# Row maxima of a unit's second chunk by column halves, and the empty-row fallback moved from flags on VectorE to a small term on TensorE

## The chip, the cores and the metric

The kernel runs on one core of one Trainium2 chip. The metric is the device time of one execution in microseconds; the median of the runs of a kernel stands for it.

## The reference

A graph attention layer over 8192 items and 8192 entities with 64 features, in float32. The adjacency matrix `adj` is an 8192 x 8192 int32 matrix of zeros and ones, about one in a thousand set.

```
scores = (x @ W @ a1)[:, None] + (ent @ W @ a2)[None, :]
e = where(scores > 0, scores, 0.2 * scores)
e = where(adj > 0, e, -9e15)
attention = softmax(e, axis=1)
h = attention @ ent + x
out = layernorm(x + elu(h))
```

A row of `adj` without any entry gets a softmax of equal values, so its attention output is the mean of all entities. This is the case that the second half of the change is about.

## The kernel before

The work is cut into 16 units. A step s (8 of them) holds 1024 rows, eight row blocks of 128; a unit u = 2s + side is one step against one half of the entities (4096 columns, 32 tiles of 128). The adjacency of a unit comes as two chunks of 2048 columns, each an 8-block buffer `marks` (three buffers rotate). GpSimd (POOL) issues the loads of a chunk as four transfers: column half 0 or 1, row blocks 0 to 3 or 4 to 7. The loads of chunk g wait on `masked` until TensorE has read the same column half of chunk g-3.

In a unit the engines do this, each in an order written out by hand:

- VectorE (DVE) prepares the marks of unit u+1 while unit u is computed. `clean` turns the adjacency into small bf16 marks (L475), two row blocks by 1024 columns at a time. `maximum` (L484) takes the largest v over the marked entries of one row block, as one custom instruction over 1024 or 2048 columns. `guard` (L516 to L528) turns the maxima into the softmax shift of the unit and writes `shift_diag`. DVE also writes six of a unit's 32 score tiles into the single buffer `dve_ps` (`write`, L562), for tiles 2, 13, 17, 21, 25 and 29; these are called write 0 to write 5. Write i of a unit waits until ScalarE has read the tile before it in that buffer. Between them DVE runs the epilogue of the step before: in a unit with side 0 `join` (L586 to L596) and `add_first` (L604 to L612), in one with side 1 `read_first`, `elu_and_mean`, `variance` and `normalise`.
- ScalarE (ACT) writes the other 26 score tiles into two `act_ps` buffers (`relu`, L375), one tile ahead of their exponentials, and does the exponentials of all 32 tiles (L385, and L388 for the tiles of `dve_ps`) into a ring `probs`.
- TensorE (PE) adds the marks times the shift to each score tile by 32 small matmuls (`turn_marks`, L787, called masks here), and multiplies the exponentials with the entities (`weighted`, L802) and with ones for the row sums (`counted`, L814). One call of either is a piece; a unit has 48 of them, shared out by `pieces_by` over the steps t. At step t PE first issues the mask of tile t+1, or of tile t+2 when that is a tile of `dve_ps`, and then its pieces. PE takes everything in order, so a mask that waits for a write of DVE holds back all that follows.
- At steps 5 to 8 of a unit PE also turns the sums of the unit before into `dve_ps` (`turn`, L834 and L836, four times), after DVE's `clear_den` has set the denominator columns to 0.0. DVE reads them in `read_first` or `join`, and only then may write 1 follow.

In DVE's order of a unit, `a` is the first and `b` the second chunk of the next unit. In both chunks row blocks 0 to 3 are maximised by column halves (1024 wide, after each half is cleaned) and row blocks 4 to 7 over all 2048 columns, once both halves are cleaned. For chunk b the order is: write 2; clean half 0; maxima of blocks 0 to 3 in half 0; (`normalise`); write 3; clean blocks 0 to 3 of half 1; maxima of blocks 0 to 3 in half 1; write 4; clean blocks 4 to 7 of half 1; full maxima of blocks 4 and 5; write 5; full maxima of blocks 6 and 7; guard; write 0 of the next unit.

For rows with no entry, `join` sets a flag where the row's sum is zero (L590), adds it to the sum (L591), and `add_first` adds flag times mean of all entities (L607, L609).

Of the kernel before, what the change touches and what calls it, by code (L numbers as in the profile page):

```python
# [5 lines left out]
def gat_resnorm_kernel(  # L6
# [31 lines left out]
    H = 2  # L38
# [55 lines left out]
    with ctx:  # L94
# [51 lines left out]
        e_b = sb("e_b", [P, NB, 1], fp32)  # L146
        e_flag = sb("e_flag", [P, NB, 1], fp32)
        e_rstd = sb("e_rstd", [P, NB, 1], fp32)
# [69 lines left out]
        NGUARD = 7  # L218
        NEPI, EPI_W, EPI_Y, EPI_LOW, EPI_X, EPI_VAR = 23, 7, 8, 14, 16, 22

# [3 lines left out]
        PIECES = UC * NB  # L224
        MAXES = 24
        assert MAXES == UC * (HN * 2 + HN)

# [191 lines left out]
        def _(dve):  # L419
# [76 lines left out]
            def passes_before(g):  # L496
                return PIECES + (g - UC) * (MAXES // UC)
# [83 lines left out]
            def join(s):  # L581
# [11 lines left out]
                chained(nc.vector.tensor_tensor(wr[:, :, :, 0], weight[:, :, :],  # L593
                                                e_a[:, :, :].rearrange("p b o -> p o b").broadcast_to([P, H, NB]), ALU.mult),
                        epi_step, n + 7)
                nc.vector.tensor_tensor(halves(y_a[:, :, :]), turned_h, halves(rows_of(wr[:, 1, :, :])), ALU.mult)\  # L596
                    .then_inc(epi_step, 1)

            def add_first(s):

                n = s * NEPI
                if s:
                    dve.wait_ge(out_stored, s * 16)
                chained(nc.vector.tensor_tensor(h_first[:, :, :], h_first[:, :, :], rows_of(wr[:, 0, :, :]), ALU.mult),  # L604
                        epi_step, n + 9)
                chained(nc.vector.tensor_tensor(y_a[:, :, :], y_a[:, :, :], h_first[:, :, :], ALU.add), epi_step, n + 10)  # L606
# [4 lines left out]
                chained(nc.vector.tensor_tensor(y_a[:, :, :], y_a[:, :, :], x_now[:, :, :], ALU.add), epi_step, n + 13)  # L611
                nc.vector.tensor_scalar(y_b[:, :, :], y_a[:, :, :], 0.0, None, ALU.min).then_inc(epi_step, 1)  # L612

            def elu_and_mean(s):

                n = s * NEPI
                dve.wait_ge(elu_exp, s + 1)
                chained(nc.vector.scalar_tensor_tensor(out=y_c[:, :, :], in0=y_a[:, :, :], scalar=0.0, in1=y_c[:, :, :],
                                                       op0=ALU.max, op1=ALU.add), epi_step, n + 15)
                chained(nc.vector.scalar_tensor_tensor(out=y_a[:, :, :], in0=y_c[:, :, :], scalar=-1.0, in1=x_now[:, :, :],  # L620
                                                       op0=ALU.add, op1=ALU.add), epi_step, n + 16)
                chained(nc.vector.tensor_reduce(e_a[:, :, 0], y_a[:, :, :], AX.X, ALU.add), epi_step, n + 17)
# [20 lines left out]
            def period(u):  # L643
# [54 lines left out]
            for n in range(PIECES):  # L698
# [25 lines left out]
        def _(pe):  # L724
# [157 lines left out]
```

## Time and profile before

| | |
|---|---|
| median of 3 runs | 1141.36 us |
| lowest and highest run | 1141.18 and 1149.14 us |
| the profiled execution, its time | 1149.66 us |
| its span, first to last instruction | 1147.9 us |
| mean granted TensorE clock | 0.969 |
| from write 0 of one unit to that of the next | 64 to 68 us |

The profiled execution is 8.3 us above the median, near the highest run. All rows come from it. Times in the rows are microseconds from the start of the span, so they say where in the 16 units an instruction lies: the unit that is looked at most, unit 4, runs from 334.1 to 399.1 and unit 5 from 399.1 to 467.0, each counted from DVE's `shift_diag` for it.

### The profile page before, as it was taken

The page shows a single profiled execution, that of the slowest core. Times are in us where ns is not written, and L with a number is a line of the kernel's source. Part 1 is how long each engine was busy: PE and PEld are TensorE (multiplying, and loading weights), DVE is VectorE, ACT ScalarE, POOL GpSimd, SP SyncE. Part 2 cuts the span into 40 slices and gives each one's busy share as a digit, 9 for nine tenths or more (in the row PEclk, how much of TensorE's full clock was granted, in tenths as well). Part 3 has the DMA queues.
Part 4 walks back from the last instruction along what each step waited for, and adds up shares of the span by engine and source line. Part 5 has one row for each costly group of instructions (what it writes and reads, how often), then busy time and mean ns, then how long its engine had stood idle before and what let it go on. Part 6 is the DMA issues. An engine that isn't in the chain of part 4 may idle for free.

```text
span 1147.9 us, 49251 instructions
## 1 busy us (share of the span) xinstructions
PE 988.1 (86%) x22888; PEld 492.9 (43%) x22888; DVE 1026.9 (89%) x1503; ACT 1025.3 (89%) x989; POOL 128.8 (11%) x151
## 2 busy tenths in 40 slices
PE   3328989899999989989998999899898989989993
PEld 2113444444444445546444445444454444445441
DVE  7979988999999998999998999999989999999224
ACT  3469999999999999999989999999999999899992
POOL 3001101110111012101110112111011111110000
PEclk8659999999999999999999999999999999999997
DMA  9996788668786788678678778877697677873000
GB/s 217 223 188 103 130 147 141 113 121 148 136 166 116 142 140 162 112 144 142 116 154 149 127 125 158 151 120 133 122 184 129 117 130 140 158 123 65 3 21 10
DMA packets 77917, 150.01 MB, mean 131 GB/s; under 512 B 10960, under 2 KB 11024, under 8 KB 77584
## 3 DMA queue, kind: packets, MB, share of 16 engines
q0 software_dynamic: 65536, 134.23, 67.6%
q1 hardware_dynamic: 12176, 12.63, 3.6%
q8 instruction: 179, 2.93, 1.0%
q14 instruction: 26, 0.21, 0.1%
HBM read 278.94 MB, written 2.13 MB: 245 GB/s over the span
## 4 chain that ended last, share of the span: by engine, by line
PE 38%; DVE 23%; issue 16%; DMA 11%; ACT 10%; POOL 1%; SPq 0%; POOLq 0%; ACTq 0%; DVEq 0%
PE h_ps L802 18%; DVE junk L484 11%; DMA marks<-in_adj_dram 10%; PE den_ps L814 10%; PE act_ps L787 8%; ACT probs L385 7%; DVE dve_ps L562 4%; DVE marks L475 3%; PE dve_ps L787 2%; ACT act_ps L375 2%; DMA ent_sb<-n_L_gnn_entity_embs_dram 1%; PE dve_ps L834 0%; POOL marks L280 0%; DVE y_a L611 0%; DVE y_a L606 0%
## 5 line engine op out<-in xcount | busy, mean ns | idle before, releaser
L484 DVE CUSTOM_DVE_ANT_0 junk<-v_bcast,marks 128x2048 bf16<-128x2048 bf16 (+1 forms) x376 | 585.6, 1606 | 2.1
L802 PE MATMUL h_ps<-probs,ent_sb 128*32 128x512 f32 x4096 | 530.4, 594 | 4.2 <-issue 4.1
L385 ACT ACTIVATE probs<-act_ps,v2k_col 128x1024 f32<-128x1024 f32 x416 | 458.1, 1101 | 48.0 <-PE act_ps L787 47.4
L375 ACT ACTIVATE act_ps<-w_bcast,v_col 128x1024 f32<-128x1024 f32 x416 | 465.0, 1118 | 10.5
L787 PEld LDWEIGHTS act_ps<-shift_diag,marks 128*32 128x32 bf16 x13312 | 241.3, 97 | 318.4 <-issue 165.6
L787 PE MATMUL act_ps<-shift_diag,marks 128*32 128x128 bf16 x13312 | 286.3, 221 | 99.0 <-ACT act_ps L375 47.7
L814 PE MATMUL den_ps<-probs,ones_f 128*32 128x512 f32 x2048 | 281.9, 592 | 1.7 <-issue 1.4
L289 POOL DMA_DIRECT2D marks<-in_adj_dram x120 | 102.8, 861 | 894.8 <-PE act_ps L787 847.9
L802 PEld LDWEIGHTS h_ps<-probs,ent_sb 128*32 128x32 f32 x4096 | 130.8, 110 | 139.1 <-issue 117.0
L475 DVE TENSOR_SCALAR marks<-marks 128x2048 bf16<-128x2048 bf16 x240 | 157.3, 707 | 32.1 <-DMA marks<-in_adj_dram 32.0
L562 DVE TENSOR_SCALAR dve_ps<-w_bcast,nv_col,vk_col 128x1024 f32<-128x1024 f32 x96 | 129.0, 1344 | 24.7 <-ACT probs L388 23.0
L814 PEld LDWEIGHTS den_ps<-probs,ones_f 128*32 128x32 f32 x2048 | 68.4, 110 | 78.7 <-issue 69.3
L388 ACT ACTIVATE probs<-dve_ps 128x1024 f32<-128x1024 f32 x96 | 97.3, 1014 | 2.4 <-PE dve_ps L787 2.4
L787 PE MATMUL dve_ps<-shift_diag,marks 128*32 128x128 bf16 x3072 | 65.3, 220 | 16.8 <-DVE dve_ps L562 12.1
L787 PEld LDWEIGHTS dve_ps<-shift_diag,marks 128*32 128x32 bf16 x3072 | 50.9, 97 | 21.6 <-DVE dve_ps L562 15.5
L834 PEld LDWEIGHTS dve_ps<-ident_f,hsum 128*128 128x128 f32 x128 | 19.0, 188 | 52.2 <-issue 50.3
L343 ACT ACTIVATE marks<-marks 128x2048 bf16<-128x2048 bf16 x6 | 11.5, 1910 | 23.1 <-DMA marks<-in_adj_dram 23.1
L834 PE MATMUL dve_ps<-ident_f,hsum 128*128 128x128 f32 x128 | 31.1, 325 | 1.0 <-DVE dve_ps L573 1.0
L484 DVE DVE_READ_ACCUMULATOR2_ANT vmax_part<- 128x1 f32 x376 | 30.8, 82 | 0.0
L312 POOL TENSOR_TENSOR e_rstd<-e_a,minus_half 128x8 f32<-128x8 f32 x8 | 18.2, 2274 | 110.7 <-DVE e_a L632 110.6
L568 DVE COPY den_sb<-den_ps 128x512 f32<-128x512 f32 x16 | 11.0, 685 | 18.1 <-PE den_ps L814 18.1
L528 DVE TENSOR_TENSOR shift_diag<-ident_b,e_round 128x1024 bf16<-128x1024 bf16 x16 | 19.5, 1218 | 0.0
(99 smaller groups left out, 265.6 us busy)
## 6 DMA issues: line engine op xcount, KB each, us to landing
marks<-in_adj_dram POOLq DMA_DIRECT2D x128, 1024.0 KB, 13.5
w_bcast<-w_kept_rows SPq DMA_DIRECT2D x8, 512.0 KB, 11.2
ent_sb<-n_L_gnn_entity_embs_dram SPq DMA_DIRECT2D x4, 512.0 KB, 6.9
probs<-in_x_dram SPq DMA_DIRECT2D x1, 2048.0 KB, 11.0
x_now<-in_x_dram SPq DMA_DIRECT2D x8, 256.0 KB, 9.2
out_dram<-y_b SPq DMA_DIRECT2D x8, 256.0 KB, 7.5
marks<-in_L_gnn_a_dram SPq DMA_DIRECT2D x2, 0.2 KB, 2.3
w_kept_rows<-w_rows SPq DMA_DIRECT2D x1, 32.0 KB, 6.0
```

The costliest lines, as they stand in the source:

```text
L289: pool.dma_start(marks[slot(g)][:, half * HN:(half + 1) * HN, h * HC:(h + 1) * HC], adj_rows[:, rows:rows + HN, at:at + HC])\
L375: nc.scalar.activation(act_ps[n % 2][:, :], w8_bcast[:, s % 2, :], ACT.Relu, bias=v8_col[:, j:j + 1]).then_inc(act_written, 1)
L385: nc.scalar.activation(probs[:, t % RING, :], act_ps[nth_of_act(u, t) % 2][:, :], ACT.Exp, bias=v2k_col[:, j:j + 1]).then_inc(exp_done, 1)
L388: nc.scalar.activation(probs[:, t % RING, :], dve_ps[:, :], ACT.Exp).then_inc(exp_done, 1)
L475: nc.vector.tensor_scalar(piece, piece, 0.0, NEAR, ALU.is_le, ALU.add).then_inc(cleaned, 1)
L484: nc.vector.tensor_tensor_reduce(out=junk[:, n % 2, 0:width], in0=v_bcast[:, first:first + width], in1=marks[slot(g)][:, b, at:at + width] ...
L528: nc.vector.tensor_tensor(shift_diag[:, u % 2, :, :], ident_b[:, :].rearrange("p (o n) -> p o n", o=1).broadcast_to([P, NB, P]), e_round[: ...
L562: nc.vector.tensor_scalar(dve_ps[:, :], w8_bcast[:, s % 2, :], nv8_col[:, j:j + 1], vk_col[:, j:j + 1], ALU.max, ALU.add).then_inc(dve_wri ...
L787: mm = nc.tensor.matmul(bank[k * G:(k + 1) * G, b * P:(b + 1) * P], marks[slot(g)][:, b, at:at + G], shift_diag[:, u % 2, b, :], start=Fal ...
L802: mm = nc.tensor.matmul(h_ps[h * F + k * G:h * F + (k + 1) * G, :], ent_sb[:, j, k * G:(k + 1) * G], probs[:, t % RING, h * HB:(h + 1) * H ...
L814: mm = nc.tensor.matmul(den_ps[at:at + G, :], ones_f[:, 0:G], probs[:, (2 * pair + i) % RING, h * HB:(h + 1) * HB], start=(pair == 0), sto ...
L834: nc.tensor.matmul(dve_ps[:, b * P:(b + 1) * P], hsum[:, b * P:(b + 1) * P], ident_f[:, :], start=(b == 0), stop=True, skip_group_check=True)
```

## The change

Two things are edited.

Row maxima: in chunk b all eight row blocks are maximised by column halves. The four maxima of blocks 4 to 7 in half 0 are placed between write 3 and the cleaning of half 1. Between write 4 and write 5 and after write 5 stand two 1024-wide maxima each, in place of two 2048-wide ones. Chunk a is as before. The count of maxima of a unit goes from 24 to 28.

Empty rows: the flags go. `clear_den` fills the denominator columns with 2**-90 in place of 0.0, and PE starts each turn with one more float32 matmul of one row of weights, 512 columns wide, that puts 2**-90 times the mean of all entities into the numerators; the four turns then add to it. The mean is scaled once ahead of the units by one more instruction on DVE. Four instructions leave the epilogue of each step: two of 8 elements per partition in `join`, two of 512 in `add_first`.

```diff
-        MAXES = 24
+        MAXES = HN * 2 + HN, HN * 4
...
             def maxes_of_half(g, h, rows):
-                dve.wait_ge(cleaned, cleaned_by(g, h, 1))
+                each = HN if g % UC == 0 else NB
+                dve.wait_ge(cleaned, cleaned_by(g, h, max(rows) // 2))
                 for b in rows:
-                    maximum(g, b, h * HC, HC, passes_before(g) + h * HN + b)
+                    maximum(g, b, h * HC, HC, passes_before(g) + h * each + b)
...
-                nc.vector.memset(dve_ps[:, HB:HB + NB], 0.0).then_inc(cleared, 1)
+                nc.vector.memset(dve_ps[:, HB:HB + NB], TINY).then_inc(cleared, 1)
...
-                chained(nc.vector.tensor_scalar(e_flag[:, :, :], e_a[:, :, :], 0.0, None, ALU.is_equal), epi_step, n + 4)
-                chained(nc.vector.tensor_tensor(e_b[:, :, :], e_a[:, :, :], e_flag[:, :, :], ALU.add), epi_step, n + 5)
-                chained(nc.vector.reciprocal(e_a[:, :, :], e_b[:, :, :]), epi_step, n + 6)
+                chained(nc.vector.reciprocal(e_b[:, :, :], e_a[:, :, :]), epi_step, n + 4)
...
-                chained(nc.vector.tensor_tensor(y_b[:, :, :], mean_ent[:, :, :].broadcast_to([P, NB, F]),
-                                                rows_of(e_flag[:, :, :]), ALU.mult), epi_step, n + 11)
-                chained(nc.vector.tensor_tensor(y_a[:, :, :], y_a[:, :, :], y_b[:, :, :], ALU.add), epi_step, n + 12)
...
                 write(u, 3)
                 if more:
+                    maxes_of_half(b, 0, range(HN, NB))
                     clean_half(b, 1, low)
                     maxes_of_half(b, 1, range(HN))
                 write(u, 4)
                 if more:
                     clean_half(b, 1, high)
-                    maxes_of_rows(b, third)
+                    maxes_of_half(b, 1, third)
                 write(u, 5)
                 if more:
-                    maxes_of_rows(b, fourth)
+                    maxes_of_half(b, 1, fourth)
...
+                    nc.vector.tensor_scalar(mean_ent[:, 0, :], mean_ent[:, 0, :], TINY, None, ALU.mult).then_inc(pro_dve, 1)
...
+                nc.tensor.matmul(dve_ps[:, 0:HB], ones_f[0:1, :], mean_ent[0:1, :, :].broadcast_to([1, NB, F]),
+                                 start=True, stop=True, skip_group_check=True)
                 nc.tensor.matmul(dve_ps[:, b * P:(b + 1) * P], hsum[:, b * P:(b + 1) * P], ident_f[:, :],
-                                 start=(b == 0), stop=True, skip_group_check=True)
+                                 start=False, stop=True, skip_group_check=True)
```

## Rows read from the trace of the kernel before

**Rows 1.** Busy time of each engine, share of the span, instructions (the page).

```profile
PE 988.1 (86%) x22888; PEld 492.9 (43%) x22888; DVE 1026.9 (89%) x1503; ACT 1025.3 (89%) x989; POOL 128.8 (11%) x151
```

**Rows 2.** Waits over the span: who waited for whom, total us, times, longest.

```profile
DVE marks L475 <- DMA marks<-in_adj_dram: 32.0, 20, 5.6
```

**Rows 3.** Groups by line: shapes, count, busy us, mean ns, idle before.

```profile
L607 DVE TENSOR_TENSOR y_b<-mean_ent,e_flag 128x512 f32<-128x512 f32 x8 | 5.5, 692 | 0.3
...
L590 DVE TENSOR_SCALAR e_flag<-e_a 128x8 f32<-128x8 f32 x8 | 1.4, 172 | 0.3
```

**Rows 4.** DVE in unit 4, in order of time: start us, us, what [idle before].

```profile
357.14 0.17 DVE L586 COPY den_both<-dve_ps 128x8 f32<-128x8 f32 x1 [0.66 <-PE dve_ps L836]
...
364.63 2.29 DVE L484 CUSTOM_DVE_ANT_0 junk<-v_bcast,marks 128x2048 bf16<-128x2048 bf16 x1
366.84 0.08 DVE L484 DVE_READ_ACCUMULATOR2_ANT vmax_part<- 128x1 f32 x1
...
377.48 1.34 DVE L562 TENSOR_SCALAR dve_ps<-w_bcast,nv_col,vk_col 128x1024 f32<-128x1024 f32 x1
...
380.05 1.23 DVE L484 CUSTOM_DVE_ANT_0 junk<-v_bcast,marks 128x1024 bf16<-128x1024 bf16 x1
...
384.64 1.34 DVE L562 TENSOR_SCALAR dve_ps<-w_bcast,nv_col,vk_col 128x1024 f32<-128x1024 f32 x1
```

**Rows 5.** DVE in unit 5: read_first's copy, write 3, the cleaning after it, write 4.

```profile
424.74 0.68 DVE L579 COPY h_first<-dve_ps 128x512 f32<-128x512 f32 x1
...
441.62 1.34 DVE L562 TENSOR_SCALAR dve_ps<-w_bcast,nv_col,vk_col 128x1024 f32<-128x1024 f32 x1
446.74 1.29 DVE L475 TENSOR_SCALAR marks<-marks 128x2048 bf16<-128x2048 bf16 x2 [3.78 <-DMA marks<-in_adj_dram]
...
452.65 1.35 DVE L562 TENSOR_SCALAR dve_ps<-w_bcast,nv_col,vk_col 128x1024 f32<-128x1024 f32 x1
```

**Rows 6.** ACT: tiles 9, 26 and 30 of unit 4, h copy, tiles 9 and 26 of unit 5.

```profile
357.14 1.10 ACT L385 ACTIVATE probs<-act_ps,v2k_col 128x1024 f32<-128x1024 f32 x1
...
391.08 1.11 ACT L385 ACTIVATE probs<-act_ps,v2k_col 128x1024 f32<-128x1024 f32 x1 [0.39 <-PE act_ps L787]
...
399.67 1.11 ACT L385 ACTIVATE probs<-act_ps,v2k_col 128x1024 f32<-128x1024 f32 x1 [1.18 <-PE act_ps L787]
...
409.02 0.60 ACT L364 ACTIVATE hsum<-h_ps 128x512 f32<-128x512 f32 x1 [0.77 <-PE den_ps L814]
...
423.67 1.10 ACT L385 ACTIVATE probs<-act_ps,v2k_col 128x1024 f32<-128x1024 f32 x1
...
457.76 1.11 ACT L385 ACTIVATE probs<-act_ps,v2k_col 128x1024 f32<-128x1024 f32 x1 [0.99 <-PE act_ps L787]
```

**Rows 7.** PE: a mask behind a turn in unit 4, and the late write 4 of unit 5.

```profile
357.26 0.63 PE L787 MATMUL act_ps<-shift_diag,marks 128*32 128x128 bf16 x32 [0.16 <-ACT act_ps L375]
...
454.06 0.63 PE L787 MATMUL dve_ps<-shift_diag,marks 128*32 128x128 bf16 x32 [2.19 <-DVE dve_ps L562]
454.51 1.89 PE L802 MATMUL h_ps<-probs,ent_sb 128*32 128x512 f32 x16
456.23 1.03 PE L814 MATMUL den_ps<-probs,ones_f 128*32 128x512 f32 x8
```

**Rows 8.** Writes 3 and 4 of unit 0 (DVE), tile 9 of units 1 and 15 (ACT).

```profile
115.83 1.34 DVE L562 TENSOR_SCALAR dve_ps<-w_bcast,nv_col,vk_col 128x1024 f32<-128x1024 f32 x1
...
124.64 1.34 DVE L562 TENSOR_SCALAR dve_ps<-w_bcast,nv_col,vk_col 128x1024 f32<-128x1024 f32 x1
...
162.49 1.09 ACT L385 ACTIVATE probs<-act_ps,v2k_col 128x1024 f32<-128x1024 f32 x1
...
1083.53 1.11 ACT L385 ACTIVATE probs<-act_ps,v2k_col 128x1024 f32<-128x1024 f32 x1 [0.45 <-PE act_ps L787]
```

**Rows 9.** Windows: length, busy of PE, PEld, DVE, ACT, POOL, granted clock, DMA.

```profile
82.00:88.00 6.00, 5.14 (x92) 2.44 (x96) 3.93 (x7) 4.90 (x5) 0.00 (x0) 0.53 0.86 162
...
448.00:456.00 8.00, 5.81 (x140) 2.63 (x136) 7.93 (x13) 6.67 (x8) 1.54 (x2) 1.00 1.03 219
```

More of the change, by code:

```diff
@@ L50, in gat_resnorm_kernel @@
     LIFT = 2.0 ** 40
+    TINY = 2.0 ** -90
     UNIT = 2.0 ** -43
@@ L146, in gat_resnorm_kernel @@
         e_b = sb("e_b", [P, NB, 1], fp32)
-        e_flag = sb("e_flag", [P, NB, 1], fp32)
         e_rstd = sb("e_rstd", [P, NB, 1], fp32)
@@ L218, in gat_resnorm_kernel @@
         NGUARD = 7
-        NEPI, EPI_W, EPI_Y, EPI_LOW, EPI_X, EPI_VAR = 23, 7, 8, 14, 16, 22
+        NEPI, EPI_W, EPI_Y, EPI_LOW, EPI_X, EPI_VAR = 19, 5, 6, 10, 12, 18
         WEIGHT_AT = 4
@@ L224, in gat_resnorm_kernel @@
         PIECES = UC * NB
-        MAXES = 24
-        assert MAXES == UC * (HN * 2 + HN)
+        MAXES = HN * 2 + HN, HN * 4
         def slot(g):
@@ L496, in passes_before @@
             def passes_before(g):
-                return PIECES + (g - UC) * (MAXES // UC)
+                return PIECES + (g // UC - 1) * sum(MAXES) + g % UC * MAXES[0]
             def maxes_of_half(g, h, rows):
-                dve.wait_ge(cleaned, cleaned_by(g, h, 1))
+                each = HN if g % UC == 0 else NB
+                dve.wait_ge(cleaned, cleaned_by(g, h, max(rows) // 2))
                 for b in rows:
-                    maximum(g, b, h * HC, HC, passes_before(g) + h * HN + b)
+                    maximum(g, b, h * HC, HC, passes_before(g) + h * each + b)
             def maxes_of_rows(g, rows):
@@ L589, in join @@
                 chained(nc.vector.tensor_tensor(e_a[:, :, 0], wd[:, 0, :], wd[:, 1, :], ALU.add), epi_step, n + 3)
-                chained(nc.vector.tensor_scalar(e_flag[:, :, :], e_a[:, :, :], 0.0, None, ALU.is_equal), epi_step, n + 4)
-                chained(nc.vector.tensor_tensor(e_b[:, :, :], e_a[:, :, :], e_flag[:, :, :], ALU.add), epi_step, n + 5)
-                chained(nc.vector.reciprocal(e_a[:, :, :], e_b[:, :, :]), epi_step, n + 6)
+                chained(nc.vector.reciprocal(e_b[:, :, :], e_a[:, :, :]), epi_step, n + 4)
                 chained(nc.vector.tensor_tensor(wr[:, :, :, 0], weight[:, :, :],
-                                                e_a[:, :, :].rearrange("p b o -> p o b").broadcast_to([P, H, NB]), ALU.mult),
-                        epi_step, n + 7)
+                                                e_b[:, :, :].rearrange("p b o -> p o b").broadcast_to([P, H, NB]), ALU.mult),
+                        epi_step, n + 5)
                 nc.vector.tensor_tensor(halves(y_a[:, :, :]), turned_h, halves(rows_of(wr[:, 1, :, :])), ALU.mult)\
@@ L604, in add_first @@
                 chained(nc.vector.tensor_tensor(h_first[:, :, :], h_first[:, :, :], rows_of(wr[:, 0, :, :]), ALU.mult),
-                        epi_step, n + 9)
-                chained(nc.vector.tensor_tensor(y_a[:, :, :], y_a[:, :, :], h_first[:, :, :], ALU.add), epi_step, n + 10)
-                chained(nc.vector.tensor_tensor(y_b[:, :, :], mean_ent[:, :, :].broadcast_to([P, NB, F]),
-                                                rows_of(e_flag[:, :, :]), ALU.mult), epi_step, n + 11)
-                chained(nc.vector.tensor_tensor(y_a[:, :, :], y_a[:, :, :], y_b[:, :, :], ALU.add), epi_step, n + 12)
+                        epi_step, n + 7)
+                chained(nc.vector.tensor_tensor(y_a[:, :, :], y_a[:, :, :], h_first[:, :, :], ALU.add), epi_step, n + 8)
                 dve.wait_ge(x_loaded, 16 * (s + 1))
-                chained(nc.vector.tensor_tensor(y_a[:, :, :], y_a[:, :, :], x_now[:, :, :], ALU.add), epi_step, n + 13)
+                chained(nc.vector.tensor_tensor(y_a[:, :, :], y_a[:, :, :], x_now[:, :, :], ALU.add), epi_step, n + 9)
                 nc.vector.tensor_scalar(y_b[:, :, :], y_a[:, :, :], 0.0, None, ALU.min).then_inc(epi_step, 1)
@@ L618, in elu_and_mean @@
                 chained(nc.vector.scalar_tensor_tensor(out=y_c[:, :, :], in0=y_a[:, :, :], scalar=0.0, in1=y_c[:, :, :],
-                                                       op0=ALU.max, op1=ALU.add), epi_step, n + 15)
+                                                       op0=ALU.max, op1=ALU.add), epi_step, n + 11)
                 chained(nc.vector.scalar_tensor_tensor(out=y_a[:, :, :], in0=y_c[:, :, :], scalar=-1.0, in1=x_now[:, :, :],
-                                                       op0=ALU.add, op1=ALU.add), epi_step, n + 16)
-                chained(nc.vector.tensor_reduce(e_a[:, :, 0], y_a[:, :, :], AX.X, ALU.add), epi_step, n + 17)
-                chained(nc.vector.tensor_scalar(e_b[:, :, :], e_a[:, :, :], -1.0 / F, None, ALU.mult), epi_step, n + 18)
+                                                       op0=ALU.add, op1=ALU.add), epi_step, n + 12)
+                chained(nc.vector.tensor_reduce(e_a[:, :, 0], y_a[:, :, :], AX.X, ALU.add), epi_step, n + 13)
+                chained(nc.vector.tensor_scalar(e_b[:, :, :], e_a[:, :, :], -1.0 / F, None, ALU.mult), epi_step, n + 14)
                 nc.vector.tensor_tensor(y_a[:, :, :], y_a[:, :, :], rows_of(e_b[:, :, :]), ALU.add).then_inc(epi_step, 1)
@@ L628, in variance @@
                 n = s * NEPI
-                dve.wait_ge(epi_step, n + 19)
-                chained(nc.vector.tensor_tensor(y_b[:, :, :], y_a[:, :, :], y_a[:, :, :], ALU.mult), epi_step, n + 20)
-                chained(nc.vector.tensor_reduce(e_b[:, :, 0], y_b[:, :, :], AX.X, ALU.add), epi_step, n + 21)
+                dve.wait_ge(epi_step, n + 15)
+                chained(nc.vector.tensor_tensor(y_b[:, :, :], y_a[:, :, :], y_a[:, :, :], ALU.mult), epi_step, n + 16)
+                chained(nc.vector.tensor_reduce(e_b[:, :, 0], y_b[:, :, :], AX.X, ALU.add), epi_step, n + 17)
                 nc.vector.tensor_scalar(e_a[:, :, :], e_b[:, :, :], 1.0 / F, EPS, ALU.mult, ALU.add).then_inc(epi_step, 1)
@@ L795, in weighted @@
                 if t == 0:
-                    pe.wait_ge(pro_dve, PRO_DVE + 1)
+                    pe.wait_ge(pro_dve, PRO_DVE + 2)
                 if t == 0 and u:
```

## The prediction

> **What bounds the kernel now.** I read the busy shares first [rows 1]: DVE 89%, ACT 89%, PE 86%. No engine is the bound by its share, so the time must be read from the loop of waits of one unit. Two fixed points of a unit serve for that: the exponential of tile 9 on ACT (call it J; at the same moment PE ends the last turn, which `join` and `read_first` wait for) and the exponential of tile 26, the first `act_ps` tile behind write 4.
>
> In unit 4 J is at 357.14 and DVE's `join` starts at that moment after waiting 0.66 us for PE [rows 4, 6]. So up to J the unit runs at ACT's pace. From J on, DVE has no idle time up to write 3 at 377.48 (20.34 behind J) and write 4 at 384.64 (7.16 on) [rows 4]. ACT's tile 26 comes at 391.08 after a wait for PE, so J to tile 26 is 33.94; from there to J of unit 5 at 423.67 it is 32.59, in which ACT waits 1.18 at tile 30 and 0.77 at the copy of h [rows 6]. Without these two it would be 30.64, ACT's own pace. In the side-1 unit 5 `read_first` comes 1.07 behind J, write 3 is 16.88 behind that copy's start [rows 5, 6], and then DVE stands still for 3.78 because the load of chunk b's half 1 isn't there [rows 5]. Write 4 is therefore 11.03 behind write 3. PE waits 2.19 for it and ACT's tile 26 comes 5.11 behind write 4's start [rows 5 to 7]. That last stretch is the one to keep: 5.11 us is what a late write 4 costs, since PE must end the mask of tile 25 (0.45), three pieces (0.86 each; two start 1.72 apart) and the mask of tile 26 before ACT can go on [rows 7]. DMA stalls of DVE add up to 32.0 us over the span [rows 2]; by the timeline 19.6 us of them, in 12 waits of which that of unit 5 is the longest, lie directly behind write 3 or write 4, where the change puts other work; the rest is at chunk a, which is not touched.
>
> **The change, part by part.**
>
> *Splitting.* A 2048-wide maximum takes 2.21 from start to start (364.63 to 366.84), four 1024-wide ones 4.59 (380.05 to 384.64), 1.15 each [rows 4]. Two halves cost 2.30 against 2.21, so 0.08 to 0.09 a row block, four row blocks a unit, 15 units: about +5 us of DVE work.
>
> *Epilogue.* Two 512-wide instructions at 0.73 (692 ns and the gap) and two small ones at 0.21 go from each step [rows 3]: -1.87 a step, -15 us of DVE work in all, 1.87 of it at the very end of the kernel, where nothing covers it.
>
> *The order around write 4.* The four maxima that are put between write 3 and write 4 take 4.59, so write 4 starts 7.16 + 4.59 = 11.75 behind write 3 in every unit, where it was 7.16 in the undisturbed one and 11.03 in the one with the DMA stall. What follows write 4 gets shorter by as much: write 5 comes 4.9 behind it instead of 7.2, `shift_diag` is not late. So the sum of DVE's work hardly moves, but write 4 has a deadline of its own: tile 25's mask stands in PE's order ahead of three pieces and the mask of tile 26. I take 5.11 from write 4 to tile 26 in every unit. What is queued behind the late write: PE's masks and pieces, then both `act_ps` buffers of ACT, and by `masked` POOL's loads of the next chunk; these come later against DVE, but DVE in turn waits at `clear_den`.
>
> *DMA stalls.* Those behind write 3 (up to 3.78 in [rows 5]) disappear under 4.59 us of maxima. Since write 4 is at 11.75 all the same, this gives nothing beyond what the late write 4 has taken.
>
> *The new matmul.* No row shows it. The nearest is a piece, four matmuls of 512 columns side by side, 0.86 [rows 7]; one matmul that fills the columns should take as long. Bounds: nothing (it fits in PE's waits, 0.16 a step at the turns [rows 7]) and twice a piece. With 0.86 to 0.97 and 0.16 given back in each of three steps, the last turn ends 0.3 to 0.5 later; I take 0.33 after J. At the end of the kernel it costs 0.86 in full. ACT's tiles 7 to 9 have over 1 us of room. The added scaling of the mean and the memset's other value cost nothing that shows (some 0.1 us in the prologue).
>
> **The sum.** J to tile 26 in a side-0 unit: 20.34 - 1.87 + 0.33 (turn) + 11.75 + 5.11 = 35.66; most side-0 units have 20.14 in place of 20.34, so 35.5. In a side-1 unit: 0.33 + 16.88 + 11.75 + 5.11 = 34.07, and 0.1 since `read_first` will come just behind the turn: 34.2. Tile 26 to the next J: 30.64 and what PE still owes. After a late write 4 `pieces_by` gives steps 23 to 28 1, 2, 2, 1, 2, 2 pieces; ten pieces (8.6) and six masks (2.7) and some 0.25 of latency bring the mask of tile 30 to 11.55 behind the end of write 4, where ACT, from tile 26 by its own pace, could take it at 11.1: a wait of 0.45; in the same way 0.25 at the copy of h. So 31.35. A side-0 unit takes 66.85, a side-1 unit 65.55.
>
> Before, the 14 stretches from J of unit 1 (162.49) to J of unit 15 (1083.53) took 921.0, 65.8 each [rows 8]. After: 7 x 66.85 + 7 x 65.5 = 926.5 (unit 1 is a little shorter), +5.5. Ahead of it: write 4 of unit 0 was 8.81 behind write 3 (115.83, 124.64) [rows 8], now 11.75, +2.9; the stretch from tile 26 (5.1 behind write 4) to J of unit 1 was 32.75, now 31.35, -1.4. Behind it: -1.87 + 0.86 = -1.0. In all +6: 1149.66 becomes about 1155.7.
>
> The profiled execution is 8.3 above the median. If its surplus is DMA stalls that the change hides, nothing of it is to be taken off, since the new loop holds none of them; if it is spread over all, all of it. I take off about a third: **1153 us**, 1.0% above the median of 1141.36. One per cent is also about what a measurement of this kernel can tell from no change.
>
> **The rivals.**
>
> *DVE's work is what counts, and write 4 isn't late* (faster). If DVE ran far enough ahead of ACT, the new order would only cover stalls. DVE's balance is +5 - 15 = -10 and the hidden stalls up to -19.6 in the profiled run, perhaps -9 in a median one: 1141.4 - 19 = 1122, or 1128 with half of the stalls. Against it: write 3 can't start before tile 17 is read and `join` not before J, and from J on the sum above is DVE work without a gap, 30.4 to write 4. It decides if J to tile 26 stays at or under 33.94. 12%.
>
> *PE owes nothing after write 4.* Tile 26 to J at 30.64 instead of 31.35, the turn fully covered: 15 x (0.7 + 0.15) = 13 less, 1142 to 1145. 28%.
>
> *PE falls behind for longer.* PE stands idle now and then for 0.5 to 1 us with no releaser (25 us over the span by its timeline). If each of these hits while PE owes work, tile 26 to J stays at about 32.2, its mean before (it was 32.59 in [rows 6]): 15 x 0.85 = +13, 1163 to 1166. 13%.
>
> *TensorE's clock falls in the wait.* In a side-0 unit PE will stand some 3 us for write 4. At the start of unit 0, after the long idle time of the prologue, the granted clock was 0.53 of full (the 1.2 GHz level); across unit 5's wait of 2.19 it stayed at 1.00 [rows 7, 9]. With the clock down, three pieces and a mask at half speed add about 3 us to write 4 to tile 26; in all side-0 units that is over 20: 1175. 4%. The Trainium skill (TensorE: Matmul & The Clock Gate, Part 1) states that an idle array drops to 4/8 of its pulses, 1.2 GHz; by that rule a longer wait for write 4 speaks against this order; the trace agrees with the level only.
>
> The forecast itself, write 4 late and 1148 to 1158, gets 43%.
>
> **How the numbers follow.** The range: 1140 at the low end (PE owes nothing, the surplus of the profiled run all taken off), 1165 at the high end (PE falls behind). Left out are the faster rival and the clock. Faster by over 1% (below 1130): 0.11. Within 1% (1130 to 1152.8): 0.42, from the second rival and the lower part of the forecast. Slower by over 1%: 0.47.
>
> **What the changed profile would show.** Write 3 to write 4 at 11.75 in all 15 units, with no DMA wait between; tile 26 at 5.1 behind write 4; PE waiting for L562's write 2 to 3 us once a unit, so that this wait grows from 19 short ones to some 35 us in sum; DMA waits of DVE down by about half; DVE waiting at `clear_den` for PE's sums, about 2 us a unit; J to J 66.9 and 65.5 in turn; one new matmul of about 0.86 ahead of the turns. I am wrong if DVE reaches write 4 with PE not yet there, which J to tile 26 under 34 would show, or if the clock column falls below 1.00 within the units.

## The result and the profile after

The changed kernel is slower: median 1170.69 us (1167.67 to 1172.51) against 1143.13 for the kernel before (the three runs of its table and one more), ratio 1.0233 with a 95% interval of 1.0197 to 1.0269. The forecast was 1153 with a range of 1140 to 1165. The direction was right; the size was not, by more than the range allowed.

The page of the changed kernel: busy time of each engine, then the granted clock by 40 slices.

```profile
PE 1008.1 (86%) x22920; PEld 477.9 (41%) x22920; DVE 1015.6 (87%) x1592; ACT 1025.2 (88%) x989; POOL 123.3 (11%) x151
...
PEclk8669999999999999999999999999999999999997
```

DVE's work fell by 11.3 us [rows 1], as the balance of part costs had it, and the span rose by 21.2 (1147.9 to 1169.1). The clock row is no help: its tenths show a 9 in every slice of the middle. The waits over the span tell more (who waited for whom, total us, times, longest). These lines answer to [rows 2].

```profile
DVE den_sb L570 <- PE den_ps L813: 46.3, 16, 12.0
...
PEld dve_ps L786 <- DVE dve_ps L564: 42.8, 18, 3.9
...
ACT probs L389 <- PE dve_ps L786: 29.5, 15, 3.1
...
DVE marks L476 <- DMA marks<-in_adj_dram: 17.9, 9, 3.4
```

DVE's wait for loads fell from 32.0 to 17.9 us, and by its timeline none is left behind write 3 or 4; all nine are at chunk a. In its place PE waits 42.8 us for DVE's writes (15.5 before), mostly once a unit, and ACT waits 15 times for the tile of that write.

Two units show what such a wait does. First unit 5, where it is short. Columns as in [rows 4 to 7]: DVE's write 4; ACT's tiles 25 and 26; PE's mask of tile 25 and the first two of the three pieces behind it.

```profile
456.56 1.34 DVE L564 TENSOR_SCALAR dve_ps<-w_bcast,nv_col,vk_col 128x1024 f32<-128x1024 f32 x1
```
```profile
458.64 1.03 ACT L389 ACTIVATE probs<-dve_ps 128x1024 f32<-128x1024 f32 x1 [0.88 <-PE dve_ps L786]
...
461.66 1.11 ACT L386 ACTIVATE probs<-act_ps,v2k_col 128x1024 f32<-128x1024 f32 x1 [0.99 <-PE act_ps L786]
```
```profile
457.95 0.63 PE L786 MATMUL dve_ps<-shift_diag,marks 128*32 128x128 bf16 x32 [1.80 <-DVE dve_ps L564]
458.41 1.89 PE L801 MATMUL h_ps<-probs,ent_sb 128*32 128x512 f32 x16
```

Then unit 12: write 3, the maxima that now stand behind it, the cleaning and write 4; ACT's same two tiles; PE.

```profile
917.50 1.34 DVE L564 TENSOR_SCALAR dve_ps<-w_bcast,nv_col,vk_col 128x1024 f32<-128x1024 f32 x1
918.75 1.21 DVE L485 CUSTOM_DVE_ANT_0 junk<-v_bcast,marks 128x1024 bf16<-128x1024 bf16 x1
...
923.33 1.28 DVE L476 TENSOR_SCALAR marks<-marks 128x2048 bf16<-128x2048 bf16 x2
...
929.24 1.34 DVE L564 TENSOR_SCALAR dve_ps<-w_bcast,nv_col,vk_col 128x1024 f32<-128x1024 f32 x1
```
```profile
931.71 1.02 ACT L389 ACTIVATE probs<-dve_ps 128x1024 f32<-128x1024 f32 x1 [2.77 <-PE dve_ps L786]
...
936.02 1.11 ACT L386 ACTIVATE probs<-act_ps,v2k_col 128x1024 f32<-128x1024 f32 x1 [2.28 <-PE act_ps L786]
```
```profile
930.64 1.02 PE L786 MATMUL dve_ps<-shift_diag,marks 128*32 128x128 bf16 x32 [3.46 <-DVE dve_ps L564]
931.44 3.22 PE L801 MATMUL h_ps<-probs,ent_sb 128*32 128x512 f32 x16
```

The same two pieces that take 1.89 us in unit 5 take 3.22 here. The windows say why (columns as in [rows 9]; the granted clock is the third figure from the end).

```profile
929.00:931.00 2.00, 0.36 (x16) 0.37 (x20) 2.00 (x4) 0.00 (x0) 0.00 (x0) 0.93 1.11 211
931.00:932.00 1.00, 1.00 (x32) 0.63 (x24) 1.00 (x3) 0.29 (x1) 0.00 (x0) 0.50 1.21 217
932.00:933.00 1.00, 1.00 (x8) 0.19 (x4) 1.00 (x3) 1.00 (x2) 0.00 (x0) 0.50 1.04 164
933.00:934.00 1.00, 1.00 (x9) 0.19 (x4) 1.00 (x3) 0.74 (x1) 0.00 (x0) 0.50 1.11 193
934.00:935.00 1.00, 1.00 (x16) 0.38 (x12) 1.00 (x3) 0.00 (x0) 0.00 (x0) 0.94 1.18 190
```

After PE's wait of 3.46 us for write 4 the clock fell to its half level (1.2 GHz), and it stayed there while PE worked off what it owed. Windows of 1 us over units 1 to 14 show such a fall in eight of them (2, 7, 8 and 10 to 14), always soon behind the start of write 4, and in none of the kernel before. It doesn't always come within the wait. In unit 10 it came before PE's mask of tile 25 could start at 794.87, in unit 7 more than 1 us after that mask had started:

```profile
794.00:795.00 1.00, 0.13 (x8) 0.14 (x12) 1.00 (x2) 0.00 (x0) 0.00 (x0) 0.58 1.11 207
```
```profile
591.55 0.63 PE L786 MATMUL dve_ps<-shift_diag,marks 128*32 128x128 bf16 x32 [3.02 <-DVE dve_ps L564]
...
592.00:593.00 1.00, 1.00 (x28) 0.31 (x18) 1.00 (x3) 0.76 (x1) 0.00 (x0) 0.89 1.10 205
```

The share of 0.58 puts the first fall at about 794.2 and that of 0.89 the second at about 592.8. The eight falls began from 0.7 us before the end of PE's wait to 1.2 us behind it. PE's waits for write 4 ahead of a fall were 2.58 to 3.73 us, those without one 1.25 to 2.73. From write 4 to tile 26 it is 5.10 or 5.11 us in the units without a fall and 6.42 to 6.80 in those with one.

Over the same stretches as in the prediction, means in us (J is the start of the exponential of tile 9, T that of tile 26; J of unit 1 is at 160.11 and J of unit 15 at 1104.73):

| | before | forecast | after |
|---|---|---|---|
| write 3 to write 4 | 8.30 | 11.75 | 11.74 |
| write 4 to T | 5.68 | 5.11 | 6.04 |
| J to T, side 0 | 33.70 | 35.5 | 36.95 |
| J to T, side 1 | 33.41 | 34.1 | 35.23 |
| T to the next J | 32.23 | 31.35 | 31.38 |
| J of unit 1 to J of unit 15 | 921.0 | 926.5 | 944.6 |

### The profile page after: what moved, and what is told of

Same layout as the page of the kernel before. It is cut to its first block, busy times and chain, and to the rows that moved or that the text cites. A ratio compares the mean times of both kernels' runs of the same rounds, so it can differ in the third digit from the quotient of the medians.

```text
span 1169.1 us, 49418 instructions
## 1 busy us (share of the span) xinstructions
PE 1008.1 (86%) x22920; PEld 477.9 (41%) x22920; DVE 1015.6 (87%) x1592; ACT 1025.2 (88%) x989; POOL 123.3 (11%) x151
## 4 chain that ended last, share of the span: by engine, by line
DVE 45%; PE 31%; issue 14%; ACT 5%; DMA 3%; SPq 1%; POOLq 0%; POOL 0%; DVEq 0%; ACTq 0%
DVE junk L485 26%; PE h_ps L801 15%; PE den_ps L813 7%; DVE marks L476 6%; DVE dve_ps L564 6%; PE act_ps L786 5%; ACT probs L386 3%; DMA marks<-in_adj_dram 2%; PE dve_ps L786 2%; ACT act_ps L376 2%; PE dve_ps L835 1%; DMA probs<-in_x_dram 1%; PE dve_ps L833 1%; SPq L252 1%; DVE vmax_part L485 1%
## 5 line engine op out<-in xcount | busy, mean ns | idle before, releaser
L485 DVE CUSTOM_DVE_ANT_0 junk<-v_bcast,marks 128x1024 bf16<-128x1024 bf16 (+1 forms) x436 | 591.1, 1404 | 1.6
L376 ACT ACTIVATE act_ps<-w_bcast,v_col 128x1024 f32<-128x1024 f32 x416 | 464.9, 1118 | 10.5
L786 PEld LDWEIGHTS act_ps<-shift_diag,marks 128*32 128x32 bf16 x13312 | 229.2, 97 | 306.5 <-issue 159.4
L786 PE MATMUL act_ps<-shift_diag,marks 128*32 128x128 bf16 x13312 | 274.3, 220 | 81.3 <-ACT act_ps L376 40.2
L813 PE MATMUL den_ps<-probs,ones_f 128*32 128x512 f32 x2048 | 275.6, 596 | 0.8 <-issue 0.8
L290 POOL DMA_DIRECT2D marks<-in_adj_dram x120 | 99.2, 832 | 917.5 <-PE act_ps L786 872.2
L801 PEld LDWEIGHTS h_ps<-probs,ent_sb 128*32 128x32 f32 x4096 | 120.2, 111 | 150.0 <-issue 135.8
L476 DVE TENSOR_SCALAR marks<-marks 128x2048 bf16<-128x2048 bf16 x240 | 155.2, 698 | 17.9 <-DMA marks<-in_adj_dram 17.9
L564 DVE TENSOR_SCALAR dve_ps<-w_bcast,nv_col,vk_col 128x1024 f32<-128x1024 f32 x96 | 129.0, 1344 | 42.8 <-ACT probs L389 41.2
L786 PE MATMUL dve_ps<-shift_diag,marks 128*32 128x128 bf16 x3072 | 63.5, 223 | 40.3 <-DVE dve_ps L564 39.5
L813 PEld LDWEIGHTS den_ps<-probs,ones_f 128*32 128x32 f32 x2048 | 62.3, 111 | 83.2 <-issue 77.8
L786 PEld LDWEIGHTS dve_ps<-shift_diag,marks 128*32 128x32 bf16 x3072 | 49.7, 98 | 44.0 <-DVE dve_ps L564 42.8
L485 DVE DVE_READ_ACCUMULATOR2_ANT vmax_part<- 128x1 f32 x436 | 34.8, 80 | 0.0
L837 PEld LDWEIGHTS dve_ps<-per_g,den_sb 128*128 128x128 f32 x128 | 19.9, 197 | 0.0
```

The source lines that it names most:

```text
L290: pool.dma_start(marks[slot(g)][:, half * HN:(half + 1) * HN, h * HC:(h + 1) * HC], adj_rows[:, rows:rows + HN, at:at + HC])\
L376: nc.scalar.activation(act_ps[n % 2][:, :], w8_bcast[:, s % 2, :], ACT.Relu, bias=v8_col[:, j:j + 1]).then_inc(act_written, 1)
L476: nc.vector.tensor_scalar(piece, piece, 0.0, NEAR, ALU.is_le, ALU.add).then_inc(cleaned, 1)
L485: nc.vector.tensor_tensor_reduce(out=junk[:, n % 2, 0:width], in0=v_bcast[:, first:first + width], in1=marks[slot(g)][:, b, at:at + width] ...
L564: nc.vector.tensor_scalar(dve_ps[:, :], w8_bcast[:, s % 2, :], nv8_col[:, j:j + 1], vk_col[:, j:j + 1], ALU.max, ALU.add).then_inc(dve_wri ...
L786: mm = nc.tensor.matmul(bank[k * G:(k + 1) * G, b * P:(b + 1) * P], marks[slot(g)][:, b, at:at + G], shift_diag[:, u % 2, b, :], start=Fal ...
```

## The experiments

Theory T is: write 4 comes late, and PE's wait for it lets the clock fall. (Elsewhere T is the start of tile 26, as in the table.) All ratios are to the kernel before on the same chip.

**Each half of the change alone.** The first takes the row maxima and their order from the changed kernel and the rest from the one before. Against the kernel before:

```diff
                 write(u, 3)
                 if more:
+                    maxes_of_half(b, 0, range(HN, NB))
                     clean_half(b, 1, low)
                     maxes_of_half(b, 1, range(HN))
                 write(u, 4)
                 if more:
                     clean_half(b, 1, high)
-                    maxes_of_rows(b, third)
+                    maxes_of_half(b, 1, third)
...
```

> Only the row maxima and their order are changed; the flags on DVE stay as before. Theory T (write 4 is late: 11.75 us behind write 3 in place of 7.2, and TensorE's clock falls to half in part of the waits for it): the loop tile 9 to tile 26 is longer than in the changed kernel by the 1.87 us of epilogue less 0.33 us of the new matmul in each side-0 unit, so some 10 us above the changed kernel, about 1180 us (ratio to before 1.03), with the clock at 0.50 behind write 4 in at least as many units as the changed kernel's 8. Rival E (the slowdown comes from the new matmul and what it delays in the turns): about as before, 1141 to 1149 us.

Measured: 1181.52 us, ratio 1.0363 (1.0335 to 1.0391). J to T is 38.64 in side-0 units and 35.21 in side-1 units, and the clock falls behind write 4 in eight of units 1 to 14, and stays down twice as long in two of them. In unit 7 it fell behind a wait of only 2.00 us, shorter than the wait of 2.19 in the kernel before that had no fall [rows 7]; waits of 2.31 and 2.45 us in units 14 and 13 of this trace had none. PE's mask of tile 25 in unit 7 and the window around it:

```profile
601.58 1.04 PE L788 MATMUL dve_ps<-shift_diag,marks 128*32 128x128 bf16 x32 [2.00 <-DVE dve_ps L562]
...
601.00:602.00 1.00, 0.42 (x20) 0.42 (x24) 1.00 (x2) 0.00 (x0) 0.00 (x0) 0.80 1.10 203
```

The second has the opposite half, the new fallback with the old maxima in their old order (in the changed kernel, the edit above reversed):

> Only the fallback for empty rows is changed (2**-90 of the mean by PE, four DVE instructions fewer a step); the maxima are as before. Theory T: DVE sets the loop between tile 9 and write 4, so 7 times about 1.5 us and 1 us at the end come back: 1130 to 1134 us (ratio 0.99), no late write 4, clock 1.00 in the units. Rival E (the new matmul is what costs): slower than before, 1155 us or more.

Measured: 1137.20 us, ratio 0.9973 (0.9954 to 0.9992), no fall of the clock in units 1 to 14. So the new maxima and their order alone cost more than the whole change, and the fallback gives back, but less than the 0.99 that was expected: J to T fell to 32.75 in side-0 units as it should, but in this trace the end of the kernel got longer, not shorter (below).

**Keeping PE busy in its wait.** In the changed kernel, matmuls of zero weights are put into PE's order ahead of its wait for write 4.

```diff
+                    if t == BY_DVE[4] and u + 1 < NU:
+                        for k in range(FILL):
+                            nc.tensor.matmul(h_ps[:, :], zero_b[:, :], v_bcast[:, 0:HB],
+                                             start=False, stop=False, skip_group_check=True)
                     pe.wait_ge(dve_written, u * ND + BY_DVE.index(t) + 1)
```

> The changed kernel, with 12 more bf16 matmuls of zero weights and 512 columns (about 2.6 us, they add zero to the h sums) in PE's order right ahead of its wait for write 4 in units 0 to 14. Theory T: PE no longer stands still for 3 us, so the clock stays at 1.00, the 6.80 us from write 4 to tile 26 in 8 units become 5.1, and the time falls by about 13 us, to 1157 us (ratio to before 1.012). Write 4 stays 11.74 behind write 3. Rival (the clock follows from something else, or its fall costs nothing that isn't waited for anyway): no change from 1170 us, or slower by the fillers in units whose wait is shorter than 2.6 us.

Measured: 1169.70 us, ratio 1.0255 (1.0232 to 1.0278). Taken alone that number speaks for the rival. The trace doesn't: the clock is 1.00 around write 4 in all 15 units. Unit 8, with PE's fillers (L783), what is left of the wait, and the pieces at full speed:

```profile
661.25 2.54 PE L783 MATMUL h_ps<-v_bcast,zero_b 128*128 128x512 bf16 x11 [0.16 <-issue]
664.25 0.63 PE L793 MATMUL dve_ps<-shift_diag,marks 128*32 128x128 bf16 x32 [0.46 <-DVE dve_ps L567]
664.71 1.89 PE L808 MATMUL h_ps<-probs,ent_sb 128*32 128x512 f32 x16
```

Tile 26 comes at 667.96 there, 5.11 behind write 4. But in side-1 units PE's own wait is mostly shorter than 12 fillers, and they push its work back. By J to T, side-0 units gained 6.5 us in all, side-1 units lost 4.6. The next run fits their number to the side.

```diff
-    FILL = 12
+    FILL = 12, 4
```

> As the run with 12 fillers, but 12 in side-0 units and 4 (0.85 us) in side-1 units, where PE's own wait is shorter than 12 of them. There the 12 fillers saved 6.5 us in the seven side-0 units and lost 4.6 us in the seven side-1 units by being longer than the wait. Theory T: the clock stays at 1.00, write 4 to tile 26 is 5.1 in all units, 1157 to 1160 us (ratio 1.013 to 1.017). Rival (the fall of the clock costs nothing): 1170 us.

Measured: 1163.70 us, ratio 1.0163 (1.0130 to 1.0196): 0.7% under the changed kernel, intervals just apart. In microseconds that is 4 to 7 above what was expected, as a ratio within it (1.013 to 1.017). In its trace J to T sums to 9.0 us less over units 1 to 14, write 4 to T alone to 9.8 less. One fall is left (unit 3, 1.7 us), three more units have T 0.4 to 0.7 late, and T to the next J has grown by 2.8 us in all. The clock's share was 13.1 us; of it 9.8 came back by filling, without any change to DVE's order.

**A smaller dose.** Only two of the four maxima stand before write 4.

```diff
-                    maxes_of_half(b, 0, range(HN, NB))
+                    maxes_from(b, 0, range(HN, HN + 2), HN)
                     clean_half(b, 1, low)
...
                 write(u, 4)
                 if more:
+                    maxes_from(b, 0, range(HN + 2, NB), NB + 2)
                     clean_half(b, 1, high)
```

> The changed kernel with only two of the four maxima of blocks 4 to 7 between write 3 and write 4, the other two behind write 4: write 4 is 9.4 us behind write 3 in place of 11.74. Theory T: PE's wait for write 4 shrinks by 2.3 us, so the clock stays at 1.00 and tile 9 to tile 26 falls to 33.5 (side 0) and 32.8 us (side 1): about 1140 us (ratio 1.00), that is 30 us for 2.3 us a unit less, of which some 13 us are the clock's. Rival (the lateness costs in proportion, no threshold in the clock): 15 x 2.3 less by the late write alone, and the clock column falls as often as in the changed kernel. Rival 2 (the place of the maxima doesn't matter): 1170 us.

Measured: 1142.16 us, ratio 0.9988 (0.9955 to 1.0021). J to T is 33.52 and 33.12 (33.5 and 32.8 expected), with no fall of the clock in units 1 to 14. J of unit 1 to J of unit 15 takes 914.4 us, 30.2 less than in the changed kernel, where the clock's part was 13.1. PE's wait for DVE's writes is small:

```profile
PEld dve_ps L793 <- DVE dve_ps L570: 11.7, 18, 1.6
```

**Write 4 first.** The four maxima stay where they were put, but write 4 follows them at once.

```diff
                     maxes_of_half(b, 0, range(HN, NB))
+                write(u, 4)
+                if more:
                     clean_half(b, 1, low)
                     maxes_of_half(b, 1, range(HN))
-                write(u, 4)
+                write(u, 5)
                 if more:
                     clean_half(b, 1, high)
                     maxes_of_half(b, 1, third)
-                write(u, 5)
-                if more:
                     maxes_of_half(b, 1, fourth)
```

> The changed kernel with write 4 moved ahead of the cleaning of half 1, and write 5 ahead of the cleaning of its blocks 4 to 7: write 4 is 5.8 us behind write 3, write 5 7.2 us behind write 4, all else as in the change. Theory T: no write is late, the clock stays at 1.00, DMA stalls behind write 3 stay covered, DVE's work of 62.6 (side 0) and 64.1 us (side 1) a unit sets the time: 1122 to 1132 us (ratio 0.98 to 0.99). Rival (the count of maxima or the new matmul costs, not the place of write 4): 1160 us or more.

Measured: 1133.71 us, ratio 0.9949 (0.9920 to 0.9977). Same instructions, same count, same bytes as the changed kernel, 28 thousandths faster; only the place of two writes differs, and the clock doesn't fall in units 1 to 14. PE's wait for DVE's writes is all but gone:

```profile
PEld dve_ps L786 <- DVE dve_ps L564: 1.5, 4, 0.5
```

What the new maxima gain in this place is not shown: the new fallback alone gave 0.9973 (0.9954 to 0.9992), the intervals overlap, and no run moves write 4 with the old maxima. The time is still 2 us above the range that was expected: side-0 units don't reach DVE's 62.6 us, since up to J they go at ACT's pace. There DVE stands idle for PE's sums, for chunk a's load and for the last turn, 3.6 us in unit 4. That suggests chunk a by halves too:

```diff
+                    maxes_of_half(a, 0, range(HN, NB))
                     clean_half(a, 1, low)
...
-                    maxes_of_rows(a, third)
+                    maxes_of_half(a, 1, third)
...
-                    maxes_of_rows(a, fourth)
+                    maxes_of_half(a, 1, fourth)
```

> The kernel with write 4 first, and chunk a by halves as well: its four maxima of blocks 4 to 7 in half 0 stand ahead of the cleaning of half 1, which moves 2.1 us of DVE work in each side-0 unit from behind tile 9, where DVE has no slack, to before it, where it stood idle 3.6 us; 0.32 us a unit more work. Theory T (what stands between tile 9 and write 3 to 5 counts): side-0 units about 1.5 us shorter, side-1 units 0.3 longer: 1125 to 1130 us (ratio 0.987 to 0.992). Rival (DVE's total work counts): 5 us more than with write 4 first, 1138 us.

Measured: 1137.74 us, ratio 0.9932 (0.9905 to 0.9958), against a higher before of 1144.15 on its chip. J to write 3 fell from 18.99 to 16.84 in side-0 units, just the 2.1 us, and DVE's wait for loads to one of 3.8 us, in unit 0. But J to T didn't fall (32.75 against 32.63): write 4 then waited for ACT instead, up to 2.1 us. Writes 3 and 4 of unit 8:

```profile
631.12 1.34 DVE L564 TENSOR_SCALAR dve_ps<-w_bcast,nv_col,vk_col 128x1024 f32<-128x1024 f32 x1
...
639.16 1.35 DVE L564 TENSOR_SCALAR dve_ps<-w_bcast,nv_col,vk_col 128x1024 f32<-128x1024 f32 x1 [2.14 <-ACT probs L389]
```

Neither expectation came true, 0.987 to 0.992 or 5 us more than with write 4 first. That it is faster than the kernel with write 4 first is not shown, as the intervals overlap; both beat the kernel before and the changed one.

**The new matmul.** In the kernel with the new fallback alone it is issued three times in place of once (the last one counts), then in the same way over 128 rows, then left out.

```diff
-                    nc.tensor.matmul(dve_ps[:, 0:HB], ones_f[0:1, :], mean_ent[0:1, :, :].broadcast_to([1, NB, F]),
-                                     start=True, stop=True, skip_group_check=True)
+                    for k in range(3):
+                        nc.tensor.matmul(dve_ps[:, 0:HB], ones_f[0:1, :], mean_ent[0:1, :, :].broadcast_to([1, NB, F]),
+                                         start=True, stop=True, skip_group_check=True)
```

> The kernel with the fallback changed alone, and its new matmul issued three times in place of once, two more of 0.86 us a turn. By the prediction's term (0.86 a matmul, 0.16 to 0.2 given back a step) the last turn comes 1.7 us later, read_first and join with it: 7 to 14 times up to 1.7, and 1.7 at the end: 1145 to 1160 us. If PE has room at the turns the loop doesn't move and only the end does: 1139 us.

Measured: 1184.82 us, ratio 1.0354 (1.0294 to 1.0414): by the ratios some 43 us for 32 matmuls, 1.4 each, far beyond what was expected. Its trace, unit 12: the matmuls, the first matmul of the turn behind them, and the clock.

```profile
899.46 3.23 PE L833 MATMUL dve_ps<-mean_ent,ones_f 1*128 1x512 f32 x6
902.62 0.80 PE L835 MATMUL dve_ps<-ident_f,hsum 128*128 128x128 f32 x2
```
```profile
900.50:901.50 1.00, 1.00 (x4) 0.48 (x3) 0.96 (x2) 0.83 (x1) 0.00 (x0) 1.00 0.00 0
901.50:902.50 1.00, 1.00 (x2) 0.00 (x0) 1.00 (x1) 0.00 (x0) 0.00 (x0) 0.64 0.03 8
902.50:903.50 1.00, 1.00 (x5) 0.88 (x4) 1.00 (x3) 0.00 (x0) 0.00 (x0) 0.50 0.00 0
```

PE has had no idle time since 898.37, and the clock falls even so; it does near these matmuls in 10 of units 1 to 14, in unit 15 and at the end. The matmul has one row of weights. With 128 rows (and the mean scaled by 1/128 more):

```diff
-                        nc.tensor.matmul(dve_ps[:, 0:HB], ones_f[0:1, :], mean_ent[0:1, :, :].broadcast_to([1, NB, F]),
+                        nc.tensor.matmul(dve_ps[:, 0:HB], ones_f[:, :], mean_ent[:, :, :].broadcast_to([P, NB, F]),
```

> The kernel that issues the new matmul three times, with 128 rows of ones and of the mean (scaled by 1/128 more) in place of one row: the same 512 columns and the same time in the array. Theory C (a matmul of one row keeps the array busy by the profile, but doesn't keep the clock up): no fall of the clock behind the turns, where the one-row kernel had it in 10 of 14 units, and some 30 us less, 1150 to 1156 us. Rival (its length alone delays the turns and the loop): 1185 us as before.

Measured: 1160.62 us, ratio 1.0149 (1.0108 to 1.0191), and no fall of the clock in units 1 to 14. That is above the 1150 to 1156 us expected: J of unit 1 to J of unit 15 takes 933.1 us, 20.1 less than with one row (953.3), but 22.2 more than with the matmul issued once (910.9). So of the 42.3 us by which the loop grew with three one-row matmuls, about half is their length and about half goes with the clock. The same place, unit 13:

```profile
885.44 2.84 PE L833 MATMUL dve_ps<-mean_ent,ones_f 128*128 128x512 f32 x6
888.12 0.38 PE L835 MATMUL dve_ps<-ident_f,hsum 128*128 128x128 f32 x2
```
```profile
886.00:888.00 2.00, 2.00 (x6) 0.93 (x5) 1.97 (x3) 1.33 (x2) 0.00 (x0) 1.00 0.00 0
888.00:889.00 1.00, 1.00 (x37) 0.86 (x39) 1.00 (x1) 0.00 (x0) 0.00 (x0) 1.00 0.03 8
```

Without the matmul, so that rows with no entry no longer get the mean:

> The kernel with the fallback changed alone, without its new matmul (left out: the mean of all entities for rows with no entry, whose numerators stay zero). By the prediction's terms the matmul costs 0.33 us in each of seven side-0 units, and at the end what the traces show, 1.1 to 1.9 us: 3 to 4 us under the kernel with it, 1133 us (ratio 0.994). If the matmul is free: no difference.

Measured: 1132.84 us, ratio 0.9911 (0.9879 to 0.9943), lower than the 0.994 that was expected and apart from the 0.9954 to 0.9992 with the matmul. From J of unit 15 to the end of the span it takes 62.5 us, 64.3 before, the 1.87 us of DVE work less; with the matmul it takes 65.0. The last `join` and its wait, without the matmul, with it, and with it in the kernel with write 4 first:

```profile
1116.31 0.17 DVE L588 COPY den_both<-dve_ps 128x8 f32<-128x8 f32 x1 [2.10 <-PE dve_ps L834]
```
```profile
1121.82 0.17 DVE L588 COPY den_both<-dve_ps 128x8 f32<-128x8 f32 x1 [4.60 <-PE dve_ps L836]
```
```profile
1116.81 0.17 DVE L588 COPY den_both<-dve_ps 128x8 f32<-128x8 f32 x1 [3.17 <-PE dve_ps L837]
```

So the matmul costs 1.1 us for itself at the end, where 0.86 was set, and another 1.4 where the clock falls during the four turns behind it. That happens in three traces: this one, the changed kernel's (0.8 us there) and that of the fitted filler. In the four others with one such matmul (12 fillers, two maxima, write 4 first, both chunks) the turns end ahead of the fall, and J of unit 15 to the end takes 63.5 us. The clock falls near the last turns without the matmul too: about 1 us behind them in the kernel before and in the one that leaves it out. In the loop the matmul costs little (J of unit 1 to J of unit 15: 909.2 without, 910.9 with it). The last run puts 128 rows into the kernel with both chunks by halves:

> The kernel with both chunks by halves and write 4 first, with the new matmul over 128 rows in place of one. Theory C: the clock no longer falls in the last four turns at the end of the kernel, 1 to 2 us less, ratio to before 0.991 to 0.993. Rival: 0.993 to 0.995, unchanged or longer by the weight load of 128 rows.

Measured: 1133.35 us, ratio 0.9937 (0.9904 to 0.9970). No difference from 0.9932 can be told; an effect of 1 or 2 us is too small for these runs. Nor was there a fall in the turns to be taken away: with one row they ended ahead of it in this kernel, and J of unit 15 to the end takes 63.5 us with one row and 63.3 with 128.

## Why the prediction was wrong

*What bounds the kernel:* right. The loop through J, DVE, write 4 and tile 26 carried the readings of the units, and moving two writes in it turned +2.3% into -0.5%.

*Splitting and the epilogue:* right as work on DVE. The busy time fell by 11.3 us, where +5 and -15 make -10.

*Write 4 at 11.75 behind write 3:* right, 11.74 in all 15 units. The covered DMA stalls gave nothing back, as said.

*The step that failed:* "I take 5.11 from write 4 to tile 26 in every unit." It held in 7 of 15 units. In the eight others it was 6.42 to 6.80, since the clock fell in PE's wait or just behind it: 13.1 us in sum, of 18.1 by which the stretch from J of unit 1 to J of unit 15 was too short in the forecast. Without them the time would be about 1157.6, an estimate, and inside the range. A clock below 1.00 within the units was also the prediction's own sign of being wrong. Of the 23.6 us by which that stretch grew over the kernel before, the clock is thus a little over half; of the other 10.5 us, the late write itself and what it moved, the forecast had 5.5. The mechanism stood among the rivals, with two numbers wrong. Its chance was 4%; the waits of side-0 units were put at some 3 us, and the only evidence held against a fall was one wait of 2.19 us without one [rows 7, 9], which is shorter. And it was priced as all side-0 units at 3 us each, where it was five of seven side-0 and three of seven side-1 units at 1.3 to 1.7 each. That its 1175 lies close to the measured 1170.69 is luck: it had over 20 us for the clock, where 13.1 were measured. The two fillers show the clock as a cause: with PE kept busy the 6.80 go back to 5.1 where the filler fits. The Trainium skill (TensorE: Matmul & The Clock Gate, Part 1) states that an idle array drops to 4/8 of its pulses, 1.2 GHz; the 0.50 in the windows of unit 12 agrees with that level. It deserved more weight than 4%.

*Other terms.* J to T was 0.2 to 0.5 us longer in 12 of 14 units even without the clock's part, 4.6 us in all: side-0 units took 18.97 from J to write 3, where 18.6 was said, and side-1 units 17.66 for 17.3. The 18.6 rests on "most side-0 units have 20.14", which misreads the trace: three of seven do, and their mean is 20.53, which would have given 18.99. PE's owed work was right: T to J is 31.38, 31.35 was said. The end was 1.0 us longer than forecast: the new matmul took 1.09 us in place of 0.86, and in this trace the clock fell during the last turns. The start was 3.9 us shorter, 2.2 of them by a shorter DMA wait of DVE in unit 0 (5.57 before, 3.41 after), which no step had.

*The deduction of about 3 us* from the profiled time was wrong too. No DMA wait is left behind write 3 or 4 that could be absent in a median run, as the text itself argued; the changed kernel's profiled execution, 1170.88 us, lies at its median.

*The rivals.* "PE owes nothing" and "PE falls behind for longer" are both excluded by T to J. "DVE's work is what counts" would have made the kernel 1.2 to 1.7% faster; even with write 4 moved out of the way it is 0.5%, and part of that is the fallback's.

What stays open: why the clock fell at a wait of 2.58 us in one unit and not at 2.73 in another, and at 2.00 but not at 2.45 with the order alone; whether the new maxima gain anything with write 4 first; and how much of the 2.8 us that T to J grew with the fitted filler belongs to the fillers.

## What to carry to other kernels

An engine that is filled to 90% has deadlines inside its order, and work that is moved ahead of one of them can cost time even if the total falls (here 4.6 us of it made J to tile 26 longer by 3.3 us in side-0 and 1.8 in side-1 units, the clock's part included): write down, for each thing that others wait for, how long after the last meeting point it now comes. If the waiting engine is TensorE, price the wait twice, once as time and once as half clock on the work behind it. One wait of that length without a fall is no evidence against it: in the changed kernel and the one with the order alone, the clock fell at waits of 2.00 to 3.77 us and stayed up at waits of 0.77 to 2.73. To cover a DMA stall, put the filler work behind the item with the deadline and ahead of the stalled one; here that was worth 28 thousandths against the same work ahead of it.

## What was not expected of the hardware

A matmul with one row of weights filled the engine's time but didn't hold the clock up. Three of them in a row, 512 columns wide in float32, take 2.84 us at full clock, as they do with 128 rows. With one row the granted clock fell to 0.50 in 10 of units 1 to 14, from 0.9 us before the end of the three matmuls to 1.5 us behind it (in unit 12 within them, so that they took 3.23); with 128 rows it stayed at 1.00 in all 14, and the ratio was 1.0149 in place of 1.0354. PE's short waits for ACT ahead of the matmuls, some 0.7 us, stand in both traces, so they don't set the two apart; each count comes from one trace. Inside the units, one such matmul was not enough to make the clock fall: none did in the kernel with the new fallback alone.
